# Normalised x of token groups 1 to 3 made with features on partitions, its moments spread through HBM, in a gated attention and FFN kernel

**Trace summary.** How to read it: one execution, slowest core, us unless ns; L and a number is a source line. 1 busy time by engine, 2 the same in 40 slices (tenths; PEclk the granted TensorE clock), 3 DMA queues, 4 the chain that set the end, 5 groups by cost and what they waited for, 6 DMA issues and landing times.

```text
span 420.6 us, 5340 instructions
## 1 busy us (share of the span) xinstructions
PE 409.2 (97%) x1994; PEld 340.5 (81%) x1994; DVE 199.3 (47%) x368; ACT 164.8 (39%) x276; POOL 65.3 (16%) x57
## 2 busy tenths in 40 slices
PE   7999999999999979999999999999999999999993
PEld 5989898878788768888888888888888888888882
DVE  1751617036988978375236422236222246322235
ACT  4718273657869643224223222223322223222220
POOL 0470312319404000000000400001300002100002
PEclk9999999999999989999999999999999999999997
DMA  7893939164325000000000200000200000100002
GB/s 262 323 339 113 369 101 368 52 235 151 139 78 223 0 4 1 2 0 0 2 0 0 101 0 2 0 1 2 100 0 0 0 0 25 75 2 0 0 2 100
DMA packets 8116, 33.33 MB, mean 79 GB/s; under 512 B 1008, under 2 KB 1008, under 8 KB 7280
## 3 DMA queue, kind: packets, MB, share of 16 engines
q1 hardware_dynamic: 8096, 33.05, 21.3%
HBM read 28.85 MB, written 12.85 MB: 99 GB/s over the span
## 4 chain that ended last, share of the span: by engine, by line
PE 96%; DVE 2%; DMA 1%; issue 0%; SPq 0%; ACT 0%
PE ps L548 19%; PE ps L547 19%; PE ps L554 9%; PE ps L555 9%; PE ps L334 8%; PE ps L336 8%; PE ps L335 8%; PE ps L353 3%; PE ps L406 3%; PE ps L463 2%; PE ps L362 2%; PE ps L491 2%; PE ps L374 1%; DMA ctx_sb<-in_ctxT 1%; PE ps L440 1%; DVE sum_sb L1053 1%
## 5 line engine op out<-in xcount | busy, mean ns | idle before, releaser
L548 PE MATMUL ps<-x2l_sb,w_sb 128*128 128x512 f32 x352 | 137.0, 389 | 0.0
L547 PE MATMUL ps<-x2h_sb,w_sb 128*128 128x512 f32 x352 | 137.0, 389 | 0.0
L1014 DVE SCALAR_TENSOR_TENSOR ps<-ps,small,silu_sb 128x512 f32<-128x512 f32 x44 | 33.4, 759 | 117.0 <-PE ps L548 114.6
L547 PEld LDWEIGHTS ps<-x2h_sb,w_sb 128*128 128x128 f32 x352 | 66.1, 188 | 14.1 <-DVE x2l_sb L931 0.5
L548 PEld LDWEIGHTS ps<-x2l_sb,w_sb 128*128 128x128 f32 x352 | 66.1, 188 | 13.6
L554 PE MATMUL ps<-w_sb,hd_sb 128*128 128x512 f32 x176 | 69.1, 392 | 0.0
L555 PE MATMUL ps<-w_sb,hd_sb 128*128 128x512 f32 x176 | 68.6, 390 | 0.0
L787 ACT ACTIVATE silu_sb<-ps,small 128x512 f32<-128x512 f32 x44 | 30.4, 690 | 84.6 <-PE ps L548 84.6
L794 ACT ACTIVATE hd_sb<-ps 128x512 fp32r<-128x512 f32 x44 | 26.3, 599 | 87.9 <-DVE ps L1014 85.8
L326 POOL TENSOR_TENSOR x_sb<-sum_sb,x_sb 128x512 f32<-128x512 f32 x14 | 18.0, 1312 | 267.3 <-DVE sum_sb L1053 267.3
L1017 DVE TENSOR_TENSOR hd_sb<-ps,hd_sb 128x512 fp32r<-128x512 f32 x44 | 30.4, 692 | 31.0 <-ACT hd_sb L794 31.0
(11 more groups left out here) (103 smaller groups left out, 511.6 us busy)
## 6 DMA issues: line engine op xcount, KB each, us to landing
w_copy<-in_wffn SPq DMA_DIRECT2D x11, 768.0 KB, 9.9
w_sb<-w_copy SPq DMA_DIRECT2D x11, 768.0 KB, 5.9
out_x<-x_sb SPq DMA_DIRECT2D x16, 256.0 KB, 2.0
x_sb<-in_x SPq DMA_DIRECT2D x3, 1024.0 KB, 13.7
ctx_sb<-in_ctxT SPq DMA_DIRECT2D x3, 1024.0 KB, 4.7
ctx_sb<-in_ctxT SPq DMA_DIRECT2D x2, 512.0 KB, 5.3
x_sb<-in_x SPq DMA_DIRECT2D x2, 512.0 KB, 7.3
wg_raw<-in_wg SPq DMA_DIRECT2D x1, 1024.0 KB, 9.4
```

Source lines behind the costliest of these rows:

```text
L547: pe.matmul(dst, w_sb[c][:, cols], x_hi, start=start, stop=False)
L548: return pe.matmul(dst, w_sb[c][:, cols], x_lo, start=False, stop=stop)
L1014: nc.vector.scalar_tensor_tensor(u, u, small[:, US0 + c:US0 + c + 1], silu_sb[:, c % 2, :], ALU.mult, ALU.mult).then_inc(hd_ok, 1)
```

**Timings so far.**

| | before |
|---|---|
| median of 3 runs | 423.47 us (421.02 to 423.67) |
| the profiled execution, own time | 422.79 us |
| its span in the trace | 420.6 us |
| TensorE busy | 409.2 us, 97% |
| VectorE / ScalarE / GpSimd busy | 199.3 / 164.8 / 65.3 us |
| mean granted clock of TensorE | 0.991 |
| DMA | 33.33 MB, 79 GB/s mean |
| the chain that ended last | PE 96%, DVE 2%, DMA 1% |

**Computes.**

```python
def _layernorm(x, axis=-1, eps=1e-05):
    m = jnp.mean(x, axis=axis, keepdims=True)
    v = jnp.var(x, axis=axis, keepdims=True)
    return (x - m) / jnp.sqrt(v + eps)

# x, ctx: (16, 128, 512), used as (4, 256, 512); 4 heads of 128
xn = _layernorm(x)
Q = jnp.einsum('bshd,hde->bshe', xn_heads, Wh)
K = jnp.einsum('bshd,hde->bshe', ctx_heads, Wh)
V = jnp.einsum('bshd,hde->bshe', ctx_heads, Wh)
scores = jnp.einsum('bshe,bthe->bhst', Q, K) / jnp.sqrt(128.)
masked = scores * Dn[None]
A = jnp.maximum(jnp.abs(masked.sum(axis=0)), 1.0)     # summed over the batch
O = jnp.einsum('hst,bthe->bshe', A, V)
Y = (O - mean(O)) / jnp.sqrt(var(O) + 1e-3) * gn_gamma + gn_beta
W = jax.nn.relu(xn @ wg_w)
x = x + jnp.tanh(g_xattn[0]) * ((W * Y) @ wo_w)
xf = _layernorm(x)
hdn = jax.nn.silu((xf @ gate_w.T) * gate_s) * ((xf @ up_w.T) * up_s)
x = x + jnp.tanh(g_ffn[0]) * ((hdn @ down_w.T) * down_s)
```

**Patch.** For groups 1 to 3, x is also given to the kernel with features on partitions (`xT`, arranged on the host) and loaded into `xr_sb`. The mean and the reciprocal deviation of each token, found with tokens on partitions as before, are stored to HBM (`stat_rows`) and loaded back as rows that every partition holds (`moments`). GpSimd subtracts the mean row, VectorE multiplies with the other row into `xT_sb`; ScalarE and VectorE make the high and the low part from there. The transposes of these groups are gone; group 0 is as before. The statistics of the next group are taken between the products of the present one, ahead of the low parts. The weight copies are split 2, 2, 2 and 5, and the last five are issued after the load of wo.

```diff
@@ -77,13 +77,13 @@
 
 W_HOME = (104, 96, 110, 116, 122, 128, 134, 32, 38, 44, 50)
 W_OF_S, W_OF_W, W_OF_O = range(1, 5), range(5, 7), range(7, CH)
-W_COPIES = (range(0, 4), range(4, 8), range(8, CH))
+W_COPIES = (range(0, 2), range(2, 4), range(4, 6), range(6, CH))
 CHECKS_A = (0, 1)
 CHECKS_B = ((2, 3, 4), (5, 6, 7, 8), (9, 10), ())
 FLAG_BANK = Z_BANKS[1]
 
 
-def build(nc, x, ctxT, WhT, Wh, wg, wo, wffn, smalls, down_s, mask, out):
+def build(nc, x, xT, ctxT, WhT, Wh, wg, wo, wffn, smalls, down_s, mask, out):
     base = -(-nc.sbuf_base // 64) * 64
     with ExitStack() as ctx:
         def at(name, offset, shape, dt=F32):
@@ -107,6 +107,7 @@
         wh_sb = at("wh_sb", 160 * KB, [H, P])
         whT_sb = at("whT_sb", 162 * KB, [H, P])
         g_sb = at("g_sb", 164 * KB, [H, P])
+        moments = at("moments", 162 * KB, [2, NT])
         mask_sb = at("mask_sb", 166 * KB, [H, P])
         ctx_hi = at("ctx_hi", 168 * KB, [H, NT], F32R)
         ctx_lo = at("ctx_lo", 176 * KB, [H, NT], F32R)
@@ -129,6 +130,7 @@
         x2n_sb = at("x2n_sb", 176 * KB, [GB, D])
         sum_sb = at("sum_sb", 176 * KB, [GB, D])
         z_sb = at("z_sb", 184 * KB, [GB, D])
+        xr_sb = at("xr_sb", 184 * KB, [H, NT])
         x2h_sb = at("x2h_sb", 184 * KB, [H, GB, S], F32R)
         x2l_sb = at("x2l_sb", 192 * KB, [H, GB, S], F32R)
         a_hi = at("a_hi", 198 * KB, [H, P], F32R)
@@ -152,11 +154,13 @@
         loall = at("loall", top + 6.625 * KB, [1])
         flag = at("flag", top + 6.6875 * KB, [1], mybir.dt.int32)
         ones = at("ones", top + 6.75 * KB, [P])
+        stat = at("stat", top + 6.5625 * KB, [2, GB])
         carrier = at("carrier", top + 6.375 * KB, [1])
         rstd2 = at("rstd2", top + 6.3125 * KB, [B])
 
         ps = ctx.enter_context(nc.psum_tensor("ps", [P, 8, 512], F32))
         w_copy = nc.dram_tensor("w_copy", (CH, P, WROW), F32).ap()
+        stat_rows = nc.dram_tensor("stat_rows", (GROUPS, 2, GB, S), F32).ap()
 
 
         whT_in, wh_in, small_in, mask_in = sem("whT_in"), sem("wh_in"), sem("small_in"), sem("mask_in")
@@ -164,6 +168,8 @@
         ctx0_in = [sem(f"ctx0_in{i}") for i in range(2)]
         x0_in = [sem(f"x0_in{i}") for i in range(2)]
         x_in, ctx_in = sem("x_in"), sem("ctx_in")
+        xr_in, mean_ok, stat_out, moments_in, xs_ok = (
+            sem("xr_in"), sem("mean_ok"), sem("stat_out"), sem("moments_in"), sem("xs_ok"))
         w_copied = [sem(f"w_copied{c}") for c in range(CH)]
         w_in = [sem(f"w_in{c}") for c in range(CH)]
         ident_ok, zero_ok, eps_ok = sem("ident_ok"), sem("zero_ok"), sem("eps_ok")
@@ -240,20 +246,47 @@
                 sp.dma_start(ctx_sb[:], ctxT[bass.ds(g, 1)].rearrange("g p h n -> (g p) h n")
                              ).then_inc(ctx_in, 16)
 
-            load_x(1)
-            load_ctx(1)
-            sp.dma_start(mask_sb[:], mask).then_inc(mask_in, 16)
-            sp.dma_start(dsg_sb[:], down_s.to_broadcast([P, D])).then_inc(ds_in, 16)
+            def load_xT(g):
+                if g == 1:
+                    sp.wait_ge(xt_mm, GB)
+                else:
+                    sp.wait_ge(xs_ok, H * (g - 1))
+                sp.dma_start(xr_sb[:], xT[g]).then_inc(xr_in, 16)
+
+            def spread_moments(g):
+                sp.wait_ge(mean_ok, g)
+                sp.wait_ge(rstd_ok, g + 1)
+                sp.dma_start(stat_rows[g].rearrange("c b s -> s c b"), stat[:],
+                             allow_slow_non_contiguous=True).then_inc(stat_out, 16)
+                if g == 1:
+                    sp.wait_ge(g_lo_ok, 1)
+                else:
+                    sp.wait_ge(xt_full, H * g)
+                sp.wait_ge(stat_out, 16 * g)
+                sp.dma_start(moments[:].rearrange("p c n -> p (c n)"),
+                             stat_rows[g:g + 1].rearrange("o c b s -> o (c b s)").to_broadcast([P, 2 * NT])
+                             ).then_inc(moments_in, 16)
+
             def copy_w(chunks):
                 for c in chunks:
                     sp.dma_start(w_copy[c], wffn[c]).then_inc(w_copied[c], 16)
 
+            load_x(1)
+            load_ctx(1)
+            load_xT(1)
+            sp.wait_ge(x_in, 16)
+            load_x(2)
+            spread_moments(1)
+            sp.dma_start(mask_sb[:], mask).then_inc(mask_in, 16)
+            sp.dma_start(dsg_sb[:], down_s.to_broadcast([P, D])).then_inc(ds_in, 16)
             copy_w(W_COPIES[0])
             for g in range(2, GROUPS):
-                sp.wait_ge(x_in, 16 * (g - 1))
-                load_x(g)
-                sp.wait_ge(ctx_in, 16 * (g - 1))
                 load_ctx(g)
+                if g + 1 < GROUPS:
+                    sp.wait_ge(x_in, 16 * g)
+                    load_x(g + 1)
+                load_xT(g)
+                spread_moments(g)
                 copy_w(W_COPIES[g - 1])
 
             def load_w(chunks):
@@ -264,7 +297,9 @@
             load_w((0,))
             sp.wait_ge(t_mm, H * GROUPS)
             sp.dma_start(wo_raw[:], wo).then_inc(wo_in, 16)
+            copy_w(W_COPIES[GROUPS - 1])
             sp.wait_ge(s_mm, GROUPS)
+            sp.wait_ge(xt_lo, B)
             load_w(W_OF_S)
             sp.wait_ge(w_mm, H * GROUPS)
             load_w(W_OF_W)
@@ -303,6 +338,12 @@
                     pool.wait_ge(ctx_hi_ok, H * (g - 1) + h + 1)
                     nc.gpsimd.tensor_tensor(ctx_lo[:, h], ctx_sb[:, h], ctx_hi[:, h].bitcast(F32),
                                             ALU.subtract).then_inc(ctx_lo_ok, 1)
+                pool.wait_ge(xr_in, 16 * g)
+                pool.wait_ge(moments_in, 16 * g)
+                pool.wait_ge(s_mm, g)
+                for k in range(H):
+                    nc.gpsimd.tensor_tensor(xT_sb[:, k].rearrange("p b s -> p (b s)"), xr_sb[:, k], moments[:, 0],
+                                            ALU.subtract).then_inc(xs_ok, 1)
             for k in range(H):
                 pool.wait_ge(wo_hi_ok, k + 1)
                 nc.gpsimd.tensor_tensor(wo_lo[:, k], wo_raw[:, k], wo_hi[:, k].bitcast(F32), ALU.subtract
@@ -393,15 +434,14 @@
                     V_tile(g, 0)
                     V_tile(g, 1)
                     T_heads(g, first)
-                    xT_tile(g, 0)
-                    xT_tile(g, 1)
                     V_tile(g, 2)
                     V_tile(g, 3)
-                    xT_tile(g, 2)
-                    xT_tile(g, 3)
                 pe.wait_ge(t_ok, H * (g + 1))
                 for b in range(GB):
-                    pe.wait_ge(xt_full, GB * g + b + 1)
+                    if first:
+                        pe.wait_ge(xt_full, b + 1)
+                    elif b == 0:
+                        pe.wait_ge(xt_full, H * (g + 1))
                     for h in range(H):
                         mm = pe.matmul(bank(S_BANK)[:, h * P:(h + 1) * P],
                                        t_sb[:, h, b * S:(b + 1) * S], xT_sb[:, h, b, :],
@@ -673,9 +713,13 @@
                 src = bank(V_BANKS[b % 2]).rearrange("p (h e) -> p h e", h=H)
                 nc.scalar.activation(v_sb[:, bass.ds(g * H, H), b, :], src, ACT.Copy).then_inc(v_ok, 1)
 
+            def xT_hi(g, k):
+                if k == 0:
+                    act.wait_ge(w_mm, H * g)
+                act.wait_ge(xt_full, H * g + k + 1)
+                nc.scalar.activation(xTh_sb[:, k], xT_sb[:, k], ACT.Copy).then_inc(xt_hi, 1)
+
             def xT_out(g, b):
-                if b == 0:
-                    act.wait_ge(w_mm, H * g)
                 act.wait_ge(xt_mm, GB * g + b + 1)
                 src = bank(TX_BANKS[b]).rearrange("p (k s) -> p k s", k=H)
                 nc.scalar.activation(xT_sb[:, :, b, :], src, ACT.Copy).then_inc(xt_full, 1)
@@ -695,12 +739,10 @@
                     V_out(g, 1)
                     act.wait_ge(s_mm, g)
                     T_out(g)
-                    xT_out(g, 0)
-                    xT_out(g, 1)
                     V_out(g, 2)
                     V_out(g, 3)
-                    xT_out(g, 2)
-                    xT_out(g, 3)
+                    for k in range(H):
+                        xT_hi(g, k)
                 if not last:
                     std_group(g + 1, 0)
                 for e in range(H):
@@ -812,46 +854,88 @@
 
                 nc.vector.memset(carrier[:], 0.0)
 
-            def x_norm(g, first=False):
-                if not first:
-                    dve.wait_ge(x_in, 16 * g)
-                    standing()
+            def x_norm_first():
                 for b in range(GB):
-                    if first and b % 2 == 0:
+                    if b % 2 == 0:
                         dve.wait_ge(x0_in[b // 2], 16)
-                    nc.vector.bn_stats(st6[:, b, :], x_sb[:, g * GB + b, :])
+                    nc.vector.bn_stats(st6[:, b, :], x_sb[:, b, :])
+                x_mean()
+                dve.wait_ge(std_ok, 1)
+                nc.vector.reciprocal(rstd[:], std[:]).then_inc(rstd_ok, 1)
+                dve.wait_ge(rstd_ok, 1)
```

(88 more changed lines are left out.)

**Forecast.** TensorE's own instruction time was taken to bound the first 90 us. From 423.5 us, less 5.3 for transposes, plus 1.0 for xTh after the last V and 0.4 for late weight block 1, came 419.6 us, range 417.0 to 423.5.

**After the run.** Slower: a run takes 3.2% more time than it did.

The change made the kernel slower: 437.37 us (median of 4 runs, 434.74 to 437.84) beside 422.76 us before (4 runs), a ratio of 1.0318, 95% interval 1.0281 to 1.0355. The profiled execution took 437.24 us, span 435.2 us beside 420.6.

The account below looks back on a forecast made before the run.

Parts of the forecast that it names:

- the term for the round trip of the moments: Store and broadcast load of the moments in groups 1 to 3: estimated 7 us of queueing and transfer, just hidden, costing nothing.
- the matmuls that hide it: On TensorE, W at about 11 us and V and T at about 4 more, covering the moments' path.
- the arithmetic behind the moments: Subtractions and products after the moments land: some 6 us on GpSimd, expected to just fit.
- The price of a wait: In the slower case, S on TensorE waits about 3 us in every group.
- The forecast's own way to a slower kernel: Store and broadcast, behind 3 MB of loads, take 8 us longer: 428 us; slower by over 1% had chance 0.14.
- The gain: On TensorE, removing 48 transposes, 16 in each of groups 1 to 3, saves 5.3 us.
- the first joint: ScalarE makes xTh only after the last V is out: about 0.3 us beyond S, 1.0 us over three groups.
- the two joints: Two tighter places: xTh after the last V, 1.0 us, and late weight block 1, 0.4 us on TensorE.
- The forecast's reading that TensorE is never idle in the first 90 us: In the stage changed, TensorE never idles at full clock; time removed from it is gained unless a new wait replaces it.
- Weight block 1: Its load queues behind five weight copies, arriving near 98 against 96.6 wanted by ScalarE; given 0.4 us on TensorE.

**Why the prediction was wrong.**

The forecast was 419.6 us, 417.0 to 423.5; the kernel took 437.4.

**The step that failed is the term for the round trip of the moments.** It was called an estimate, 7 us of queueing and transfer, and no row of the trace before had a transfer of that shape. It took 12.8, 15.6 and 15.5 us in the three groups, in group 3: 10.7 us from the issue of the store of 1,024 single numbers to the issue of the load that waits for it, and 4.8 us for the load of 512 KB. With that, and 7.0 us of subtraction and product behind it, the last product came 22.5 us after the statistics, with about 17.5 us of matmuls to hide it. The matmuls of the scores waited 6.4, 3.8 and 5.1 us in the three groups. The other terms of this step were less far off: the matmuls that hide it were put at 15 us (11 and 4) and last 17.5, and the arithmetic behind the moments was put at 6 us and took 7.0.

**The main cause is the store's form: 1,024 single numbers of 4 B that lie side by side in HBM.** With this store alone put down as one run of 32 B for each partition, and every other transfer and instruction kept (so each token gets the moments of another), the kernel took 423.42 us, ratio to before 0.9999 (0.9964 to 1.0034) in place of 1.0318. With the rows also read back in the right order, with a stride, it took 425.47 us, ratio 1.0053. By itself in an idle queue the store of the change took 8.4 us and the one in runs of 32 B took 1.4. It isn't the number of packets: 1,024 single numbers 64 B apart took 2.9 us, 128 side by side 7.9 us, and the same 128 at 32 B distance 1.4 us. Nor is it the queue, for the largest part: in group 3 the DMA engines moved nothing for 8.7 us while the store was outstanding.

The Trainium skill, page "DMA: Bandwidth & Descriptors", section "Specifications", puts line rate at 512 B and more, and says that below it a read-modify-write is made. No run here shows whether that is what takes the time. Being under 512 B is not enough for it: here 128 packets of 32 B, or of 4 B at 32 B distance, took 1.4 us. The same page, section "Anatomy of one DMA — SWDGE (gpsimd) path", says of transfers issued by GpSimd that the semaphore fires only once the last byte is confirmed in the target memory, with most of some 2 us in that receipt. This store was issued by SyncE; the trace agrees that the time lies behind the DMA engines, which stood at a share of 0.00, but it was 8.7 us.

**The price of a wait was too low.** The forecast's own way to a slower kernel was a round trip 8 us longer, and it gave 428 us. The extra length was right, 8.5 us, though the reason given for it, 3 MB of loads ahead in the queue, was absent in group 3, where the store took longest; that the sizes match is luck. It then put the waits at about 3 us a group, where its own figures (7 + 8 + 6 us against 15) give 6. The waits were 15.3 us in all rather than about 9, and TensorE's granted clock fell after two of them, so two of the three score blocks ran at 5.7 and 6.5 us instead of 3.5: 5.1 us more, in no term of the forecast.

**The gain had the right size, its total only in part.** 48 transposes were to give 5.3 us. With the round trip left out and constants for the moments, the time from the first block of scores to the last fell by 4.2 us, from 67.9 to 63.7, at full clock in both; the rest of the 5.3 is the first joint below. It also shows that four subtractions on GpSimd and four products on VectorE hide, as was said. That kernel took 418.9 us in one run, close to the forecast's 419.6, and part of that is luck. The kernel before took 423.4 us in the median, but its executions fall into two kinds. In those with a mean granted clock of 0.991 or 0.992 it took 423.2 to 425.7 us, and in the trace before, with a mean of 0.991, the clock stood at 0.50 for 3 us after a wait of 2.4 us in stage B. In those with 0.995 or 0.996 it took 420.8 to 421.2 us. The run without round trip, at 0.996, had the same 2.4 us wait and no such fall. Like beside like the gain is 2.2 us; the terms give 2.4, 5.3 for the transposes, less 1.4 and 0.5 for the two joints, less 1.0 because TensorE started late on the first loads. The forecast's reading that TensorE is never idle in the first 90 us holds from 20 us on, where the change acts; 2.5 us are lost before.

**The two small joints.** The 1.0 us for the matmuls of W waiting on the low parts of x has the right sign and is a little small: in that same run W began 1.4 us later behind the scores, summed over three groups. Weight block 1 did come late once the round trip was short. Without a round trip ScalarE waited 1.3 us for it and 0.5 us reached TensorE, where 0.4 was forecast; with the fast store it was 1.8 and 1.1. In the changed kernel it was in time, as all else was 15 us late.

**What keeps the repaired form from gaining.** With the fast store alone the kernel is no faster than before, 4.5 us above the run without round trip. By the traces 2.4 of these lie before the last block of scores: it waits 3.0 us, most of it in group 2, where the store went out behind 3 MB of ctx, x and xT and needed 7.6 us. Another 0.6 us is block 1. Some 1.6 us is the fall of the clock in stage B, to 0.50 after a wait of 2.5 us, which the run without round trip did not have. So about 3 us of the 4.5 lie between the two kernels and the rest between two executions; the 418.9 us is a single run.

**What to carry to other kernels.**

Price a transfer by its shape, not by its bytes: 4 KB took 8.4 us as single numbers side by side and 1.4 us as runs of 32 B. Where a result goes through HBM within a tight ring, the chain is store, its landing, load and use, and it starts behind whatever was queued before; find a row for each, and if the trace has none of that shape, widen the range instead of guessing. And where TensorE has no idle time, a wait of 5 us can cost more than 5 us, as the work behind it may run at half clock: 6.5 us for a block of 3.5. The length of the wait alone does not tell: after 3.3 us the clock fell in two runs, after 3.75 us in the changed kernel it did not, and after 2.4 us it fell in one trace and not in another. And when a change is worth 1%, compare executions with the same granted clock: the kernel before has two kinds that lie 2 us apart.

**What the runs showed that was not expected.**

- Small writes close together in HBM: 128 writes side by side took 7.9 us with 4 B each, 2.8 us with 8 B and 1.4 us with 16 B or 32 B; 128 of 4 B at 32 B or 64 B distance took 1.4. With 1,024 of 4 B it was 8.4 to 8.9 us side by side, 2.9 at 64 B and 4.1 at 512 B distance.
- VectorE's product of two SBUF tiles took 0.68 us with GpSimd idle and 1.15 to 1.76 us while GpSimd subtracted. The Trainium skill, page "GPSIMD Engine Reference", section "8. Key points", says that the two share SBUF interfaces and contend when VectorE has two SBUF inputs; the trace agrees, with these numbers.
- A second input read with a stride of 32 B made GpSimd's four subtractions of 128x512 take 8.0 to 8.2 us in place of 5.8 to 5.9.
- "issue" before an instruction can hide a DMA: 9.34 us of it ahead of GpSimd were the rest of the store and the spread load. SyncE's own waits showed it.
